# A graph layer's sorted scatter: seven groups of chunks instead of six

**Profiler page.** The page is one execution under the profiler, slowest core; times in us unless marked ns, Lnnn a source line. Parts: engine busy times, 40 slices in busy tenths (PEclk is TensorE's granted clock), DMA queues, the critical chain, the costliest instruction groups (busy, mean ns, idle before and its releaser), DMA issues.

```text
span 719.0 us, 19276 instructions
## 1 busy us (share of the span) xinstructions
PE 470.0 (65%) x6523; PEld 378.8 (53%) x6523; DVE 500.4 (70%) x1456; ACT 227.9 (32%) x430; POOL 445.5 (62%) x467
## 2 busy tenths in 40 slices
PE   0563365554117786768776868876777787767775
PEld 0423333322116665656665757765666666656654
DVE  5773566664014888867867688786898899878871
ACT  2221100001013434424433434343443444433332
POOL 5303567777777777777777777777777777700000
PEclk9999999999999899978998888899899999999978
DMA  5731758773243434343333244433344222031001
GB/s 156 252 105 38 241 189 247 219 217 72 75 124 91 90 102 100 76 113 89 96 97 89 62 120 101 96 93 109 78 105 107 85 71 70 29 90 46 2 2 45
DMA packets 65749, 75.31 MB, mean 105 GB/s; under 512 B 26172, under 2 KB 40010, under 8 KB 65647
## 3 DMA queue, kind: packets, MB, share of 16 engines
q1 hardware_dynamic: 42565, 39.42, 23.6%
q10 hardware_dynamic: 9770, 20.70, 7.9%
q0 software_dynamic: 13312, 13.87, 6.1%
HBM read 38.24 MB, written 35.70 MB: 103 GB/s over the span
## 4 chain that ended last, share of the span: by engine, by line
POOL 47%; issue 19%; PE 16%; DVE 8%; DMA 5%; ACT 2%; SPq 2%; POOLq 0%; DVEq 0%; ACTq 0%
POOL binned L671 47%; PE acc L1270 2%; PE z_ps L1261 2%; PE za_ps L1244 2%; PE za_ps L1252 2%; DMA binned<-rows,row_of 1%; PE acc L1127 1%; DMA b_table<-ab_parts 1%; DMA arena<-in_src_dram 1%; SPq L491 1%; DMA back<-binned 1%; ACT e L761 1%; DVE bench L1013 1%; PE z_ps L1259 1%; DVE bench L901 1%
## 5 line engine op out<-in xcount | busy, mean ns | idle before, releaser
L671 POOL DMA_INDIRECT binned<-rows,row_of x416 | 428.7, 1030 | 174.1 <-issue 165.2
L1202 PE MATMUL p_ps<-window,onehot 122*128 122x65 bf16 x416 | 59.0, 212 | 117.3 <-issue 55.3
L1013 DVE TENSOR_SCALAR bench<-count_bf,back 128x128 bf16<-128x128 bf16 x560 | 100.3, 265 | 32.1 <-DMA back<-binned 32.1
L747 ACT COPY rows<-p_ps 128x260 f32<-128x260 f32 x104 | 39.2, 377 | 257.9 <-DMA binned<-rows,row_of 147.3
L1202 PEld LDWEIGHTS p_ps<-window,onehot 122*128 122x128 bf16 x416 | 44.4, 108 | 131.7 <-issue 109.7
L1022 DVE TENSOR_TENSOR bench<-za_ps,back 128x512 f32<-128x512 f32 x70 | 48.3, 690 | 63.6 <-PE za_ps L1244 58.0
L1261 PE MATMUL z_ps<-we,e 128*128 128x128 f32 x560 | 91.7, 313 | 0.0
L761 ACT ACTIVATE e<-za_ps,be_col 128x512 f32<-128x512 f32 x70 | 48.1, 688 | 125.0 <-PE za_ps L1252 125.0
L1261 PEld LDWEIGHTS z_ps<-we,e 128*128 128x128 f32 x560 | 77.1, 213 | 17.9 <-issue 17.9
L1270 PE MATMUL acc<-message,bench 128*128 128x64 bf16 x560 | 69.6, 204 | 20.3 <-DVE message_low L1050 20.2
L1244 PE MATMUL za_ps<-ab_parts,bench 125*128 x1680 | 71.1, 205 | 11.5 <-issue 6.9
(11 more groups left out here) (189 smaller groups left out, 738.4 us busy)
## 6 DMA issues: line engine op xcount, KB each, us to landing
back<-binned SPq DMA_DIRECT2D x70, 260.0 KB
dst_bc<-dst_rows SPq DMA_DIRECT2D x104, 112.0 KB
binned<-rows,row_of POOLq DMA_INDIRECT x416
window<-b_table SPq DMA_DIRECT2D x104, 42.0 KB
binned<-zeros ACTq DMA_DIRECT2D x1, 3900.0 KB, 14.5
binned<-zeros ACTq DMA_DIRECT2D x1, 3380.0 KB, 13.5
binned<-zeros ACTq DMA_DIRECT2D x1, 3120.0 KB, 12.8
binned<-zeros ACTq DMA_DIRECT2D x1, 2860.0 KB
```

The lines of the kernel that those rows point to most:

```text
L671: nc.gpsimd.indirect_dma_start(out=binned[g][:, :], out_offset=bass.IndirectOffsetOnAxis(ap=row_of[g][:, t:t + 1], axis=0), in_=rows[c % R ...
L1013: last = nc.vector.tensor_scalar(of_node[k % EH][:, t, :], count_bf[:, :], back[s][:, t, F:FW], None, ALU.is_equal)
L1202: nc.tensor.matmul(p_ps[:, j * FW:(j + 1) * FW], onehot[s][0:K1, edges], window[s][0:K1, HI * F:PF + 1], start=(j == 0), stop=False)
```

**Old kernel.**

| | us |
|---|---|
| median of three runs | 715.25 (715.22 to 722.18) |
| the profiled execution: time, span | 720.78, 719.0 |
| busy: TensorE matmul, VectorE | 470.0, 500.4 |
| busy: GpSimd, ScalarE | 445.5, 227.9 |
| GpSimd's scatters (416 of 1,030 ns) | 428.7 |
| ScalarE's row copies, idle before them until a scatter was done | 147.3 |

**Computes.**

```python
h = jnp.maximum(_layernorm(x, axis=-1), 0.0)
row, col = src, dst
radial = jnp.sum(edge_attr_3 ** 2, axis=1, keepdims=True)
edge_in = jnp.concatenate([h[row], h[col], radial], axis=1)
e = silu(edge_in @ We1 + be1)
e = silu(e @ We2 + be2)
e = e * sigmoid(e @ Wa + ba)
agg = segment_sum(e, row, num_segments=3125)
out = silu(jnp.concatenate([h, agg], axis=1) @ Wn1 + bn1) @ Wn2 + bn2
return x + out
```

**Modification.** The list of group sizes, in chunks, is another one; the sum is 104 in both. The number of tiles of a group, its octets, the places of the ticks among the chunks, the tables in DRAM and the pieces in which a group's rows are ranked all follow from it.

```diff
-    BINS = [24, 20, 18, 16, 14, 12]
+    BINS = [26, 22, 18, 14, 12, 8, 4]
     NBINS = len(BINS)
     first_chunk = [sum(BINS[:g]) for g in range(NBINS + 1)]
     OCT = 8
     octets = [-(-(TILES * n + (NB * (P - 1)) // P) // OCT) for n in BINS]
```

**Outcome.** The kernel now needs 2.3% more time.

With the new list the kernel takes 734.32 us (median of four runs) against 717.37 us for the kernel before in the same comparison: 1.0232 times as long, with a 95% interval of 1.0168 to 1.0297, or about +17 us. The interval lies wholly above 1, so the loss is clear of noise; whether it is more than 2% is not. The forecast was 725 us, 718 to 731; the direction was right and the size was not.

The account below looks back on a forecast made before the run. The octet stream through TensorE, VectorE and ScalarE, not GpSimd's scatters, was taken to set the end. Two octets more at 5.87 us, less 2.6, plus 1, gave +10 us: 725 us, range 718 to 731.

Parts of the forecast that it names:

- the wait for the last group's rows: Before the last group's octets: VectorE stood 2.73 us for these rows; the new list removes this wait, saving 2.6 us.
- the octet stream sets the end, not the scatters: Whole kernel: octets through TensorE, VectorE and ScalarE set the end; GpSimd's 416 scatters should end where they end now.
- the sum behind the copy of chunk 97: From that copy to the last octet: 21 octets for 19, 2 x 5.87 us more, less 2.6 us of wait.
- a larger first group costs nothing at the start: Kernel start: ranking 26 chunks takes about 2 us more on VectorE, hidden because the first product waits until 62.52 us.
- denser octets in chunks 71 to 96 may cost about 1 us: Ahead of the copy of chunk 97, which was expected at 564.71 us in both lists: denser octets may add about 1 us.
- The price of an octet: After the last scatter, 636.79 to 689.60 us in the kernel before: each octet takes 5.87 us.

**Why the forecast had the direction and missed the size.**

**The main cause.** Each group's table is padded by itself, so seven groups have 73 octets for 70, and late in the kernel, where the octets follow one another almost without a pause, each costs its 5.8 us. The old six groups with three octets of pure padding in the last group took 734.78 us, the change 734.32, the kernel before 717.4 to 717.5. The old list with only its last group split into 8 and 4 took 735.19 us, so the whole loss comes without any change to the first groups. The changed kernel with three octets fewer took 721.15 us. In the change itself the loss has two parts. The fourth group's first octet starts at 512.48 us for 498.95, 13.5 us later. From there to the last octet it takes 192.6 us for 190.7: one octet more (31 for 30), less the wait for the last group's rows.

**Right: the octet stream sets the end, not the scatters.** GpSimd's last scatter started at 621.9 us for 626.2, and the kernel ended 15.8 us later. Between 640 and 680 us GpSimd does nothing, and VectorE is the busiest engine. Busy times of the engines in two stretches of the kernel after (columns: length, TensorE matmuls, weight loads, VectorE, ScalarE, GpSimd, granted clock, DMA share, GB/s):

```profile
640.00:660.00 20.00, 14.49 (x240) 12.30 (x235) 18.53 (x51) 8.51 (x15) 0.00 (x0) 1.00 0.22 54
660.00:680.00 20.00, 15.64 (x225) 13.39 (x226) 17.89 (x48) 8.23 (x14) 0.00 (x0) 0.91 0.17 43
```

VectorE works 36.42 of these 40 us (91%), TensorE's matmuls 30.13. The Trainium skill, page "Perfetto Trace Analysis", section "Identifying the Most-Contended Engine", takes the share of busy time as the measure for VectorE and advises to begin with the engine that has the highest. By that rule VectorE is the engine to begin with here, and the trace agrees: 91% in these 40 us, and 71% of the whole span. No run changed VectorE's work, so it is not shown that this work sets an octet's price.

**Right: the sum behind the copy of chunk 97.** In both lists the fifth group's octets start behind this copy. Two octets more from there on at 5.87 us, less 2.6 us for the last group's rows, which the small group no longer waits for, were to give +9.1. From that copy to the last octet the trace has 689.60 - 564.71 = 124.9 us before and 705.10 - 571.15 = 133.9 after: +9.1. The last group's first octet, which had stood 2.73 us for its rows, started without a wait.

**Right: a larger first group costs nothing at the start.** Its ranking ended at 57.09 us for 56.50, and the first product waited for another load until 61.76. The first octet began 7.6 us later (217.66 us for 210.09), but by the copy of chunk 85 that was made up: 502.63 us for 502.15.

**Wrong: "denser octets in chunks 71 to 96 may cost about 1 us".** This term of the sum, what is lost ahead of the copy of chunk 97, was 6.4 us: the copy came at 571.15 us for 564.71. The fourth group's first octet began 13.5 us later (512.48 us for 498.95), and from there to the copy the new list has 10 octets for 11, 58.7 us for 65.8. The prediction looked at the end of the fifth group, which is chunk 91 in both lists, and not at that of the fourth: the first four groups of the new list hold 80 chunks for 78, and the fourth's first load stands behind chunk 86 for chunk 84. The slack that could have hidden this was gone, too: before, copies still waited for scatters up to chunk 95, in the new list only up to chunk 73 (436.37 us).

The octet more ahead of that copy (52 for 51) does not explain the delay alone. With the new sizes and one octet fewer in the third group, the fourth group began at 512.50 us and the copy came at 572.37, no earlier than in the change. The old list with three padding octets more in its first three groups began its fourth group at 506.00 us. With the old sizes of the first five groups and only the last group split, the copy came at 565.32 us, and the time was paid behind it. No run moved the place of the fourth group alone, so how the 13.5 us divide between its place and the two octets more ahead of it stays open.

The forecast fell 9 us short. Of these, 5.4 us are this term (6.4 for 1), and 2.1 us lie in the kernel before, which took 717.37 us in the comparison and 715.25 us in the runs that the forecast started from. The rest, 1.6 us, is less than the spread of the changed kernel's four runs (733.41 to 736.77 us).

**How much slack there is, by runs.** With three padding octets in the first three of six groups, where the copies do wait for scatters, the kernel took 721.84 us, +4.2 us (1.7 to 6.6) for the same 73 octets. With one octet cut from the third, fifth and last of the seven groups it took 721.15 us, 13.2 us less than the change. Whether the 0.3% left above the kernel before holds a cost of the new sizes is not settled by the times: the interval of that comparison, -0.04% to +0.64%, includes none. In one trace of each, the last of 70 octets stands at 692.71 us with the new sizes and at 689.60 with the old.

**The price of an octet** was forecast as 5.87 us; from octet 60 to 72 the kernel after took (705.10 - 635.55) / 12 = 5.80 us.

**What to carry to other kernels.**

A smaller last piece pays only if the end waits for the last piece; here the stream behind it was nearly dense and had 2.6 us of such waits to give, while the group more brought 24 tiles of padding, three octets of 5.8 us. Before a cost in the middle of a stream is called hidden, look for the last wait that shows slack in the new order of work, not only in the old one: the new order moves that point (here from chunk 95 to chunk 73, and to chunk 81 with the octets back at 70). Look also for fixed points, such as a load that is issued at a group's first step: the new sizes moved that of the fourth group, and work taken out ahead of it came back as waits.

**What the runs showed of the hardware.**

The time of one kernel varies from run to run, in part with TensorE's granted clock (given as a share of full speed): the ten runs with the padding in the first groups lie between 715.94 us, at a mean granted clock of 0.962, and 726.03 us, at 0.932. The clock does not settle it alone: two runs of the kernel before took 716.36 us at 0.919 and 716.17 us at 0.945. The range of those ten runs, 10.1 us, is more than the 4.2 us by which that kernel's median stands above the kernel before, so a single run of each could not have told them apart.
